# ScalarE copies the second weight of each expert visit, and TensorE reads one x offset a visit

## The edit

ScalarE also copies the w3 of a visit, 256 columns, out of w3T into one of four buffers, after the copy of its w12, and loads the offsets of w3 for it (two loads of four every fourth visit instead of one). `down` then reads that buffer at a fixed address and waits for the copy. TensorE loads only x offsets, one a visit, and does so between the first and the second product of the `up` before.

```diff
+        w3_now = [sb(f"w3_now{n}", [128, H]) for n in range(4)]
...
+            def copy_w3(i, experts3):
+
+                wait(act, "down_p", i - 3)
+                act.activation(w3_now[i % 4][:, :], w3T[:, bass.ds(experts3[i], H)], ACT.Copy).then_inc(s["now3_done"], 1)
...
             def load_experts(i):
...
+                _, more = nc.values_load_multi_w_load_instructions(
+                    table[1:2, i:i + n], engines=[mybir.EngineType.Activation], min_val=0, max_val=(E - 1) * H,
...
             load_experts(0)
             copy_weights(0, experts)
             copy_weights(1, experts)
+            copy_w3(0, experts3)
+            copy_w3(1, experts3)
...
                     copy_weights(i + 2, experts)
+                    copy_w3(i + 2, experts3)
...
-            xs, w3s = {}, {}
-
-            def load_offsets(i):
-
-                n = min(4, VISITS - i)
+            xs = {}
+
+            def load_x_offset(i):
+
                 _, values = nc.values_load_multi_w_load_instructions(
-                    table[0:1, i:i + n], engines=[mybir.EngineType.PE], min_val=0, max_val=(BLOCKS - 1) * D,
+                    table[0:1, i:i + 1], engines=[mybir.EngineType.PE], min_val=0, max_val=(BLOCKS - 1) * D,
...
-                _, more = nc.values_load_multi_w_load_instructions(
-                    table[1:2, i:i + n], engines=[mybir.EngineType.PE], min_val=0, max_val=(E - 1) * H,
...
                     last = pe.matmul(bank[i % 3][:, c_ * 128:(c_ + 1) * 128], w12_now[i % 3][:, c_ * 128:(c_ + 1) * 128],
                                      x_flat[:, bass.ds(xs[i], 128)], start=True, stop=True)
+                    if c_ == 0 and i + 1 < VISITS:
+                        load_x_offset(i + 1)
                 last.then_inc(s["up_p"], 1)
...
                 wait(pe, "hid_done", i + 1)
+                wait(pe, "now3_done", i + 1)
                 wait(pe, "acc_done", i - 1)
                 to = bank[3 + i % 2][:, 0:D]
-                pe.matmul(to, hid[i % 3][:, 0:128], w3T[:, bass.ds(w3s[i], H)][:, 0:128], start=True, stop=False)
-                pe.matmul(to, hid[i % 3][:, 128:256], w3T[:, bass.ds(w3s[i], H)][:, 128:256], start=False, stop=True)\
+                pe.matmul(to, hid[i % 3][:, 0:128], w3_now[i % 4][:, 0:128], start=True, stop=False)
+                pe.matmul(to, hid[i % 3][:, 128:256], w3_now[i % 4][:, 128:256], start=False, stop=True)\
                     .then_inc(s["down_p"], 1)
...
             pe.wait_ge(s["table_done"], 1)
+            load_x_offset(0)
             for k in range(AHEAD):
                 turn(k)
             for i in range(VISITS + 2):
-                if i % 4 == 0 and i < VISITS:
-                    load_offsets(i)
...
```

More of the change, by code:

```diff
@@ L219, in adaln_block @@
             hits_p prev_p list_p token_done table_done
-            xT_p xT_done acc0_done now_done up_p silu_done hid_done down_p acc_done scale_done fin_done""".split() \
+            xT_p xT_done acc0_done now_done now3_done up_p silu_done hid_done down_p acc_done scale_done fin_done""".split() \
             + [f"rows_in{n}" for n in range(IN_FLIGHT)] + [f"stored{n}" for n in range(IN_FLIGHT)]
@@ L713, in copy_weights @@
                 act.activation(w12_now[i % 3][:, :], w12T[:, bass.ds(experts[i], H2)], ACT.Copy).then_inc(s["now_done"], 1)
-            experts = {}
+            def copy_w3(i, experts3):
+                wait(act, "down_p", i - 3)
+                act.activation(w3_now[i % 4][:, :], w3T[:, bass.ds(experts3[i], H)], ACT.Copy).then_inc(s["now3_done"], 1)
+            experts, experts3 = {}, {}
             def load_experts(i):
@@ L722, in load_experts @@
                     skip_runtime_bounds_check_because="the table is made on the chip from counts of at most E experts")
+                _, more = nc.values_load_multi_w_load_instructions(
+                    table[1:2, i:i + n], engines=[mybir.EngineType.Activation], min_val=0, max_val=(E - 1) * H,
+                    skip_runtime_bounds_check_because="the table is made on the chip from counts of at most E experts")
                 for m in range(n):
-                    experts[i + m] = values[m]
+                    experts[i + m], experts3[i + m] = values[m], more[m]
             load_experts(0)
@@ L1435, in turn @@
                     .then_inc(s["xT_p"], 1)
-            xs, w3s = {}, {}
-            def load_offsets(i):
-                n = min(4, VISITS - i)
+            xs = {}
+            def load_x_offset(i):
                 _, values = nc.values_load_multi_w_load_instructions(
-                    table[0:1, i:i + n], engines=[mybir.EngineType.PE], min_val=0, max_val=(BLOCKS - 1) * D,
+                    table[0:1, i:i + 1], engines=[mybir.EngineType.PE], min_val=0, max_val=(BLOCKS - 1) * D,
                     skip_runtime_bounds_check_because="the table is made on the chip from at most 32 blocks")
-                _, more = nc.values_load_multi_w_load_instructions(
-                    table[1:2, i:i + n], engines=[mybir.EngineType.PE], min_val=0, max_val=(E - 1) * H,
-                    skip_runtime_bounds_check_because="the table is made on the chip from at most 8 experts")
-                for m in range(n):
-                    xs[i + m], w3s[i + m] = values[m], more[m]
+                xs[i] = values[0]
             def up(i, xs):
@@ L1459, in up, with down @@
                                      x_flat[:, bass.ds(xs[i], 128)], start=True, stop=True)
+                    if c_ == 0 and i + 1 < VISITS:
+                        load_x_offset(i + 1)
                 last.then_inc(s["up_p"], 1)
-            def down(i, w3s):
+            def down(i):
                 wait(pe, "hid_done", i + 1)
+                wait(pe, "now3_done", i + 1)
                 wait(pe, "acc_done", i - 1)
                 to = bank[3 + i % 2][:, 0:D]
-                pe.matmul(to, hid[i % 3][:, 0:128], w3T[:, bass.ds(w3s[i], H)][:, 0:128], start=True, stop=False)
-                pe.matmul(to, hid[i % 3][:, 128:256], w3T[:, bass.ds(w3s[i], H)][:, 128:256], start=False, stop=True)\
+                pe.matmul(to, hid[i % 3][:, 0:128], w3_now[i % 4][:, 0:128], start=True, stop=False)
+                pe.matmul(to, hid[i % 3][:, 128:256], w3_now[i % 4][:, 128:256], start=False, stop=True)\
                     .then_inc(s["down_p"], 1)
             pe.wait_ge(s["table_done"], 1)
+            load_x_offset(0)
             for k in range(AHEAD):
@@ L1481, in _ @@
                 if i >= 2:
-                    down(i - 2, w3s)
+                    down(i - 2)
 _INS = ['L0_attn_x', 'L0_attn_ln_g', 'L0_attn_ln_b', 'L0_attn_W_qkv', 'L0_attn_b_qkv', 'L0_attn_W_gate', 'L0_attn_b_gate',
```

## What the kernel has to compute

```python
...
x = x + ga * _L0_attn_ref(h, ...)
h = _layernorm(x, axis=-1) * (1 + cb) + sb
scores = jnp.einsum('btd,ed->bte', h, gate_w)        # 8 * 512 tokens, d = 128, e = 8
topk_scores, topk_idx = jax.lax.top_k(scores, 2)
topk_probs = jax.nn.softmax(topk_scores, axis=-1)
total_probs = jnp.sum(jax.nn.one_hot(topk_idx, E) * topk_probs[..., None], axis=-2)
h12 = jnp.einsum('btd,ehd->bteh', h, w12)            # 512 columns out of 128
h1, h2 = (h12[..., :H], h12[..., H:])                # H = 256
hidden = jax.nn.silu(h1) * h2
expert_out = jnp.einsum('bteh,edh->bted', hidden, w3)
y = jnp.sum(total_probs[..., None] * expert_out, axis=-2)
return x + gb * y
```

## Baseline

| what | before |
|---|---|
| time, median of three | 426.81 us (426.73 to 426.87) |
| the profiled execution: its time, its span | 431.53 us, 429.8 us |
| stage of the visits | about 262 to 415 us of the span |
| TensorE busy in 330 to 380 us | 45.24 of 50 us, granted clock 1.00 |
| ScalarE, VectorE busy there | 26.14 us, 30.41 us |
| silu 128x256 on ScalarE, mean of one | 384 ns |
| copy of w12 128x512 on ScalarE, mean of one | 622 ns |
| `hid` on VectorE, mean of one | 421 ns |

### Its profile

How to read it: one execution, slowest core, us unless ns; L and a number is a source line. 1 busy time by engine, 2 the same in 40 slices (tenths; PEclk the granted TensorE clock), 3 DMA queues, 4 the chain that set the end, 5 groups by cost and what they waited for, 6 DMA issues and landing times.

```text
span 429.8 us, 7032 instructions
## 1 busy us (share of the span) xinstructions
PE 348.3 (81%) x1966; PEld 235.1 (55%) x1966; DVE 267.3 (62%) x689; ACT 216.0 (50%) x429; POOL 221.0 (51%) x219
## 2 busy tenths in 40 slices
PE   1995999979989987696635959898989898989971
PEld 1551233323343432255525848787878788878860
DVE  2653899959878897945397223444456565655651
ACT  2449898848785654233312015555555555555530
POOL 4011899999999999953302077710035222322221
PEclk9999899969998998878675557999999999999995
DMA  5852710000010101111130045520012100000000
GB/s 166 246 146 54 100 44 24 2 25 0 26 49 0 53 0 49 30 44 44 31 37 2 0 129 159 163 58 2 2 37 71 38 19 21 21 20 26 19 21 12
DMA packets 28882, 21.37 MB, mean 50 GB/s; under 512 B 7063, under 2 KB 25902, under 8 KB 28846
## 3 DMA queue, kind: packets, MB, share of 16 engines
q1 hardware_dynamic: 25728, 12.39, 11.9%
q0 software_dynamic: 3072, 8.52, 6.9%
q10 hardware_dynamic: 46, 0.01, 0.0%
HBM read 14.50 MB, written 8.52 MB: 54 GB/s over the span
## 4 chain that ended last, share of the span: by engine, by line
PE 24%; issue 18%; POOL 11%; DVE 5%; ACT 2%; DMA 1%; DVEq 0%; POOLq 0%; ACTq 0%
PE psum L1458 10%; POOL out_dram L440 6%; PE psum L1467 2%; POOL xn L386 2%; PE psum L1415 2%; PE psum L1468 2%; PE psum L1417 2%; ACT w_now L713 1%; PE psum L1309 1%; POOL qkv_j L371 1%; DVE kvsum L888 1%; POOL blk L429 1%; PE psum L1268 1%; PE psum L1276 1%; PE psum L1259 1%
## 5 line engine op out<-in xcount | busy, mean ns | idle before, releaser
L1458 PE MATMUL psum<-x_all,w_now 128*128 x728 | 100.7, 283 | 11.5 <-ACT w_now L713 9.4
L1458 PEld LDWEIGHTS psum<-x_all,w_now 128*128 128x128 f32 x728 | 90.9, 196 | 15.7 <-issue 15.7
L888 DVE TENSOR_TENSOR_SCAN kvsum<-rho,psum 128x512 f32<-128x512 f32 x64 | 76.3, 1208 | 18.2 <-POOL qkv_j L371 13.1
L371 POOL TENSOR_TENSOR qkv_j<-kvsum,qk_k 128x512 f32<-128x512 f32 x64 | 84.3, 1339 | 1.4 <-POOL qk_k L355 0.5
L440 POOL DMA_INDIRECT out_dram<-blk,token_of x32 | 31.1, 972 | 103.8 <-DVE blk L1119 103.8
L735 ACT ACTIVATE act_h<-psum 128x256 f32<-128x256 f32 x91 | 35.0, 384 | 82.8 <-PE psum L1458 82.8
L1143 DVE TENSOR_TENSOR hid<-act_h,psum 128x256 f32<-128x256 f32 x91 | 38.3, 421 | 58.3 <-ACT act_h L735 52.6
L713 ACT ACTIVATE w_now<-w12T 128x512 f32 x91 | 56.5, 622 | 20.2 <-DVE table L1095 20.2
L1467 PE MATMUL psum<-w3T,hid 128*128 x182 | 40.5, 305 | 7.2 <-issue 3.3
L429 POOL DMA_INDIRECT blk<-token_rows,token_of x32 | 31.4, 982 | 24.8 <-DVE token_of L1079 15.3
L1259 PE MATMUL psum<-vT,selv 32*128 32x512 f32 x128 | 37.3, 657 | 6.3 <-DVE kvsum L888 3.9
(11 more groups left out here) (215 smaller groups left out, 603.5 us busy)
## 6 DMA issues: line engine op xcount, KB each, us to landing
w_nat<-in_L_ffn_w_dram SPq DMA_DIRECT2D x8, 256.0 KB, 3.8
token_rows<-gb_rows SPq DMA_DIRECT2D x8, 256.0 KB, 12.0
token_rows<-x_all SPq DMA_DIRECT2D x8, 256.0 KB, 2.4
token_rows<-h_row SPq DMA_DIRECT2D x8, 256.0 KB, 3.4
w_nat<-in_L_ffn_w_dram SPq DMA_DIRECT2D x8, 128.0 KB, 3.9
x_all<-in_L_attn_x_dram SPq DMA_DIRECT2D x1, 512.0 KB, 3.9
blk<-token_rows,token_of POOLq DMA_INDIRECT x32, 3.1
out_dram<-blk,token_of POOLq DMA_INDIRECT x32, 2.2
```

Source lines behind the costliest of these rows:

```text
L371: pool.tensor_tensor(qkv_j[j][:, :], kvsum[g % NK][:, :], qk_k[n % 2][:, :], ALU.mult)\
L888: dve.tensor_tensor_scan(kvsum[g % NK][:, :], rho[n % 2][:, :], rep_bank(n, j), 0.0, ALU.mult, ALU.add).then_inc(s["kvsum_done"], 1)
L1458: last = pe.matmul(bank[i % 3][:, c_ * 128:(c_ + 1) * 128], w12_now[i % 3][:, c_ * 128:(c_ + 1) * 128], x_flat[:, bass.ds(xs[i], 128)], st ...
```

## On the chip

New time over old: 0.974, so faster.

The kernel after takes 417.36 us (median of four runs, 414.15 to 419.93) against 426.84 us before; the ratio is 0.974 (0.968 to 0.980). It is 9.5 us faster.

The account below looks back on a forecast made before the run. TensorE was taken to set the pace of the visits from 262 to 415 us. About 10.5 us gained at its load stops, less 4.5 us for late silus, gave about 6 us: 421 us, range 415.5 to 427.5.

Parts of the forecast that it names:

- The stop of two register loads ahead of every fourth up product: TensorE's two offset loads idle it 0.66 us before `up`; removing them gains 0.45 us a batch, about 10.5 us in all.
- what VectorE's own loads take back: With `up` 0.6 us earlier, `down` finds VectorE's `weigh` unfinished after its offset loads, leaving 0.45 us a batch.
- silus that come late behind ScalarE's new copy: ScalarE's second load, behind a copy waiting for `down`, delays a silu about 0.2 us every fourth visit: 4.5 us lost.
- The 0.42 us that the forecast took for a load of ScalarE: Length assumed for ScalarE's second offset load, behind the copy, every fourth visit: about 0.42 us.
- TensorE's queue runs ahead of its products: Within `up` the queue runs ahead, so most of each 0.33 us single load (91 in all) is hidden.
- the 0.1 us a load that was forecast: Part of each 0.33 us TensorE load inside `up` estimated to show: 0.1 us, covered by other waits or the 0.45 us.
- The forecast's case for a slower kernel: Queue doesn't run ahead within `up`, loads eat the gain, late silus add 0.3 us a batch: about 432 us; slower 0.20.

## Afterwards

### Why the prediction was right in direction and too low in size

The main cause: TensorE no longer handles the offset of the second weight, and that took two things out of its instruction stream, each worth about half. The times here run from the fifth up product to the start of the last scatter of the output, a stretch in which TensorE's granted clock is 1.00 in every profile until the visits are done. The kernel before took 158.1 us there and the changed one 145.8 to 146.4 us in three profiled executions, some 12 us less. (Counted from the making of the visit table it is 171.3 against 157.3 us, 14.0 us less; but there the clock was 0.51 over the first 12 us before and 0.61 after. With TensorE's instructions of before and a clock of 0.65, the way to the fifth up product took 11.7 us instead of 13.2.)

- The stop of two register loads ahead of every fourth up product was forecast as the whole gain, 10.5 us, after what VectorE's own loads take back. It was over-sized: with both loads moved inside the up product, one a visit each, and nothing else changed, the stretch took 152.6 us, a gain of 5.5 us. The idle time ahead of the up products did go, from 15.7 to 0.9 us, but the idle time ahead of the down products grew by 6.4 us, and the up products' weight loads took 3.5 us longer.
- The step that was missing: before, the address of the second weight was computed in every visit by an instruction that stood between the wait of the down product and the product. With the changed kernel made to compute that address anew in every visit, its copies and loads kept, the stretch took 152.9 us; with the same addresses computed once for each buffer it took 146.3 us. These 6.5 us are the other half. A down product that waited for VectorE began 0.23 us after its release with the address instruction and 0.12 us without. By the order of the timeline it stands in the chain that holds the visits: silu, gate product, accumulation, down product, next up product.
- The forecast took 4.5 us off for silus that come late behind ScalarE's new copy. Nothing of that shows: with the copies, loads and waits added to the kernel before and their results unread, the stretch took 158.4 us, against 158.1 us without them. ScalarE's idle time ahead of the silus fell from 82.8 to 48.5 us in that run, and in the changed kernel 31.8 us of it are left. The 0.42 us that the forecast took for a load of ScalarE came from two loads; the median of all 23 is 0.31 us.
- That TensorE's queue runs ahead of its products, so that a load inside the up product hardly shows, was right for the changed kernel, and better than the 0.1 us a load that was forecast: the weight loads of the up products took 91.1 us and idled 0.1 us over all 91 visits (90.9 and 15.7 us before). With an address instruction in the way as well they took 93.2 us and idled 1.1 us.
- That VectorE takes part of the gain back was right: the down product now waits some 0.7 us for it every fourth visit. It goes further than was said. With the x offsets put back ahead of the up product, four at a time, the stretch took 146.3 us, no more than the changed kernel: one stop of one load is covered by that wait. So where the x loads stand matters little once the second weight's offsets are gone.

The sum was -10.5 + 4.5 = -6 us; what the runs show is -5.5 for the loads, -6.5 for the address instruction, and nothing that is clear of the 0.6 us between equal kernels for the second load a visit or for ScalarE. That the forecast came near is in part luck: 5 us too much for the loads stood against 6.5 us that it didn't have, and against 4.5 us that it took off for nothing. The whole kernel gained less at the median, 9.5 us, since two of the four executions of the changed kernel took some 5 us more; the two shorter ones, 414.15 and 415.19 us, lie some 12 us below before, and below the 415.5 us at which the forecast's range begins. In the profiled one of the longer two the table came 4.8 us later than in another execution of the same program, with TensorE's clock at its lower level from 185 to 195 us. Of two profiles in which the table came equally early, one with TensorE's stream of before and one of the changed kernel, the second is 12.5 us shorter. The other times have no trace, so that their spread comes from there too is argued and not shown.

The forecast's case for a slower kernel doesn't add up to its 432 us: 0.3 us a batch over 23 batches is 6.9 us, which gives 433.7 us with the gain merely eaten.

### What to carry to other kernels

Where an engine's operand is addressed by a register that changes, look in its stream for the address instruction and for the wait that it stands behind: here a down product that waited started 0.11 us later for it. An engine with idle time can copy the operand to a fixed place, which takes away both the loads and the address instructions of the engine that sets the pace. Price a stop by what is waiting behind it: with the second weight copied one load ahead of the product was free, and in the kernel before two in a row were not. And before two traces are compared by a stretch, look whether the granted clock is the same in both: here that was 1.5 us of a difference of 14.0.

### What was not expected of the hardware

A register load from the table took 0.30 us for one offset and 0.33 us for four on TensorE (medians of 300 and 334 ns), so four in one load cost hardly more than one. The Trainium skill, in "DMA: Bandwidth & Descriptors", section "Latency and other measured facts", gives about 600 ns as the floor of a `tensor_load`; the loads here, out of on-chip memory, took about half of that, and the measurement decides.

An address instruction between a wait and its product delays the product by about 0.11 us (0.23 against 0.12 us from the end of the release to the start), while an address held ready in a register costs nothing that shows (146.3 against 145.8 to 146.4 us from the fifth up product to the last scatter).
